# A graph network's node rows, multiplied by the layer matrices where they are made instead of where they are summed

**Profiler page.** The page is one execution under the profiler, slowest core; times in us unless marked ns, Lnnn a source line. Parts: engine busy times, 40 slices in busy tenths (PEclk is TensorE's granted clock), DMA queues, the critical chain, the costliest instruction groups (busy, mean ns, idle before and its releaser), DMA issues.

```text
span 5807.6 us, 105416 instructions
## 1 busy us (share of the span) xinstructions
PE 4723.5 (81%) x17414; PEld 2236.8 (39%) x17415; DVE 3100.3 (53%) x8522; ACT 2429.4 (42%) x6372; POOL 2765.5 (48%) x3491
## 2 busy tenths in 40 slices
PE   2103677899999557789999899999999999999998
PEld 1101223344444113344555444444444444444444
DVE  7862122334444112234444377777777777777776
ACT  0251012334545001112222266666666666666565
POOL 0246766555553677566554144444433333333332
PEclk9998778899999678899999999999999999999999
DMA  2125666666665666566666344344433343333333
GB/s 82 54 101 161 197 190 190 185 192 212 207 191 158 181 198 196 186 189 205 207 205 189 120 126 119 113 119 118 121 113 116 117 120 115 115 112 117 112 116 97
DMA packets 405451, 865.45 MB, mean 149 GB/s; under 512 B 59957, under 2 KB 167733, under 8 KB 405286
## 3 DMA queue, kind: packets, MB, share of 16 engines
q0 software_dynamic: 195840, 641.89, 37.5%
q1 hardware_dynamic: 209574, 223.17, 11.9%
HBM read 762.10 MB, written 102.72 MB: 149 GB/s over the span
## 4 chain that ended last, share of the span: by engine, by line
PE 39%; issue 18%; DVE 12%; DVEq 7%; ACT 7%; POOL 6%; ACTq 5%; DMA 3%; POOLq 2%; SPq 0%
PE bank L1181 11%; PE bank L1146 11%; POOL ring L518 5%; DVEq L1031 3%; PE bank L1278 3%; PE bank L1196 3%; ACT dense_w L721 3%; ACT hB L710 3%; DVE hA L1039 2%; ACTq L707 2%; DMA ring<-tab_d,idx 2%; DVEq L1041 2%; DVE hA L1025 2%; PE bank L1223 2%; PE bank L1173 2%
## 5 line engine op out<-in xcount | busy, mean ns | idle before, releaser
L518 POOL DMA_INDIRECT ring<-tab_d,idx x1568 | 1572.5, 1003 | 967.3 <-PE bank L1146 501.2
L1278 PE MATMUL bank<-dense_w,oh 128*128 128x512 f32 x3520 | 1621.8, 604 | 64.5 <-DVE dense_w L1048 63.9
L1146 PE MATMUL bank<-ring,ohp 128*128 x3904 | 1060.9, 433 | 700.2 <-POOLq L530 700.2
L484 POOL DMA_INDIRECT ring<-up_d,idx x880 | 879.6, 1000 | 497.1 <-POOL idx L480 348.4
L721 ACT ACTIVATE dense_w<-hA,hC 128x128 f32<-128x128 f32 x2640 | 819.8, 389 | 655.2 <-DVE hA L1039 655.2
L1278 PEld LDWEIGHTS bank<-dense_w,oh 128*128 128x128 f32 x3520 | 634.8, 190 | 856.8 <-issue 669.4
L1146 PEld LDWEIGHTS bank<-ring,ohp 128*128 x3904 | 415.9, 107 | 1326.4 <-issue 988.8
L929 DVE TENSOR_TENSOR ohp<-iota_w,dst_f 128x512 f32 x392 | 265.5, 693 | 933.5 <-PE bank L1146 929.5
L1181 PE MATMUL bank<-dense_w,AT 128*128 128x512 f32 x1568 | 689.3, 593 | 0.0
L480 POOL COPY idx<-src_i 128x2 int32 x440 | 80.6, 183 | 1063.0 <-DVE dense_w L1048 973.2
L1025 DVE SCALAR_TENSOR_TENSOR hA<-ring,hC,hB 128x128 f32<-128x128 f32 x880 | 270.6, 349 | 491.2 <-ACT hB L710 426.9
(11 more groups left out here) (165 smaller groups left out, 4443.5 us busy)
## 6 DMA issues: line engine op xcount, KB each, us to landing
hC<-hid_d SPq DMA_DIRECT2D x440, 64.0 KB, 2.0
tab_d<-tout SPq DMA_DIRECT2D x98, 256.0 KB, 2.1
tw<-tab_d SPq DMA_DIRECT2D x98, 256.0 KB, 2.8
ring<-tab_d,idx POOLq DMA_INDIRECT x1568, 3.8
hid_d<-hC SPq DMA_DIRECT2D x98, 256.0 KB, 4.1
ring<-up_d,idx POOLq DMA_INDIRECT x880, 3.4
r_d<-r SPq DMA_DIRECT2D x49, 256.0 KB, 4.6
r0w<-r_d SPq DMA_DIRECT2D x49, 256.0 KB, 2.7
```

The lines of the kernel that those rows point to most:

```text
L484: g_.indirect_dma_start(ring_v[:, b, k, :], None, table, bass.IndirectOffsetOnAxis(idx_t[:, b, k:k + 1], 0)).then_inc(S["got"][b], 16)
L518: g_.indirect_dma_start(ring_h[:, b, k, :], None, table, bass.IndirectOffsetOnAxis(idx_b[:, b, k:k + 1], 0)).then_inc(S["got"][b], 16)
L1146: ins = pe.matmul(bank[0][:, :], ohp_b[:, bass.ds(at, 1), k, :].rearrange("p b n -> p (b n)"), ring_b[:, bass.ds(slot, 1), k, h, :].rearra ...
L1278: ins = pe.matmul(bank[h][:, :], oh[:, b, k, :], msg[:, b, k, h, :], start=False, stop=False, skip_group_check=True)
```

**Starting point.**

| what | before |
|---|---|
| time, median of 3 | 5808.46 us |
| profiled execution, its time | 5809.47 us |
| span, first to last instruction | 5807.6 us |
| mean granted TensorE clock | 0.947 |
| PE busy | 4723.5 us (81%) |
| DVE (VectorE) busy | 3100.3 us (53%) |
| ACT (ScalarE) busy | 2429.4 us (42%) |
| POOL (GpSimd) busy | 2765.5 us (48%) |

**Computes.**

```python
dst = (6250 * uniform ** 2.0)            # sorted
h = relu(layernorm(x))
# first network: two graph layers, then a projection
def gcn_conv(x, row, col, W, b):         # edges and one self loop per node
    xw = x @ W
    deg = segment_sum(1, col)
    norm = rsqrt(deg)[row] * rsqrt(deg)[col]
    return segment_sum(norm[:, None] * xw[row], col) + b
h = layernorm(h) * g0 + be0
h = relu(gcn_conv(h, row, col, W0, b0) + h @ lw0.T + lb0);  first = h
h = layernorm(h) * g1 + be1
h = relu(gcn_conv(h, row, col, W1, b1) + h @ lw1.T + lb1)
x = x + (first + h) @ pw.T + pb
# second network: a radial network per edge, messages, sum by dst
h = relu(layernorm(x)); s0, s1 = h[:, :128] @ W_up0, h[:, 128:] x W_up1
t = silu(silu(silu(edge_feats @ W1m) @ W2m) @ W3m)       # 64 wide
tpw = t @ W4m
out = x + linear(segment_sum(products(tpw, s0[src], s1[src], edge_attrs), dst))
```

**Patch.** The table of a layer now holds the rows already multiplied by that layer's convolution matrix, and a second array `hl_d` holds the rows times the loop matrix plus bias. So the norm stage gets transposes and two products per tile, software-pipelined by one pair, and so does the second norm in layer 0. In the layers the self rows are added by two products with a 16-bit identity, and a window's sum is only scaled and added to its row of `hl_d`. The radial network moves from layer 0 to layer 1. The degree one-hots read 16-bit operands with the eight tiles innermost, and the work on ranges and bounds moves behind them; the bound of a table's size now takes the largest column norm of the matrix, from squares of the weights summed on TensorE ahead of the degree count.

```diff
 # degree one-hots, VectorE
+            ve.tensor_copy(iota_t[:, :, :], iota[:, :].unsqueeze(2).broadcast_to([P, P, 8]))
-                    ve.tensor_tensor(ohl[:, b, :, :], iota[:, :].unsqueeze(1).broadcast_to([P, 8, P]),
-                                     lo_f[:, at].unsqueeze(2).broadcast_to([P, 8, P]), ALU.is_equal)
+                    ve.tensor_tensor(ohl[:, b, :, :], iota_t[:, :, :], lo_f[:, at].unsqueeze(1).broadcast_to([P, P, 8]),
+                                     ALU.is_equal)
...
 # TensorE, ahead of the degree count
+            for L in range(2):
+                pe.wait_ge(sq_ready, L + 1)
+                for i in range(KC):
+                    ins = pe.matmul(bank[7 - 2 * L][:, :], ones, wsq[:, i, :], start=(i == 0), stop=(i == KC - 1))
+                ins.then_inc(sq_sum, 1)
...
 # norm stage, TensorE
+            def turn_tiles(base, j, bs):
+                for b in bs:
+                    pe.wait_ge(n_g, base + 1 + b)
...
+                    for i in range(4):
+                        ins = pe.transpose(bank[b][:, i * P:(i + 1) * P], t32[:, b, i * P:(i + 1) * P], ident[:, :])
+                    ins.then_inc(n_tr, 1)
+            def project_tiles(base, j, bs):
+                for b in bs:
+                    pe.wait_ge(n_ht, base + 1 + b)
...
+                    for i in range(4):
+                        pe.matmul(bank[2 + b][:, :], AT[:, b * 4 + i, :], W["W0"][:, i, :], start=(i == 0), stop=(i == 3))
+                    for i in range(4):
+                        ins = pe.matmul(bank[4 + b][:, :], AT[:, b * 4 + i, :], W["lw0"][:, i, :], start=(i == 0),
+                                        stop=(i == 3))
+                    ins.then_inc(n_mm, 1)
+            def node_tiles(j):
+                turn_tiles(j * 2, j, (0, 1))
+                project_tiles(j * 2, j, (0, 1))
...
 # norm stage, ScalarE
+            def table_tiles(base, j, bs):
                 for b in bs:
-                    ac.wait_ge(n_t32, base + 1 + b)
+                    ac.wait_ge(n_tr, base + 1 + b)
...
+                    ac.copy(AT[:, b * 4:b * 4 + 4, :],
+                            bank[b][:, :].rearrange("p (c n) -> p c n", c=4)).then_inc(n_ht, 1)
+                for b in bs:
+                    ac.wait_ge(n_mm, base + 1 + b)
                     after(ac, t_st[b], j, 16)
-                    ac.copy(tout[:, b, 0:D], t32[:, b, :]).then_inc(n_hi, 1)
-            looped(ac, lambda j: norm_tiles(j * 2, j, (0, 1)), NW // 2)
+                    ac.mul(tout[:, b, 0:D], bank[2 + b][:, :], col(dup[:, 0, :], base + b)).then_inc(n_hi, 1)
+            with ac.Fori(2, NW // 2) as j:
+                norm_tiles(j * 2, j, (0, 1))
+                table_tiles(j * 2 - 2, j - 1, (0, 1))
...
 # norm stage, VectorE (its loop: norm_tiles of j, then table_tiles of j-1)
+            def table_tiles(base, j, bs):
                 for b in bs:
+                    ve.wait_ge(n_hi, base + 1 + b)
+                    ve.scalar_tensor_tensor(out=tout[:, b, D:], in0=bank[2 + b][:, :], scalar=col(dup[:, 0, :], base + b),
+                                            in1=tout[:, b, 0:D], op0=ALU.mult, op1=ALU.subtract).then_inc(n_out, 1)
+                    after(ve, hl_st[b], j, 16)
+                    ve.tensor_tensor(hl_out[b][:, :], bank[4 + b][:, :], bia["b0"][:, :], ALU.add).then_inc(n_hl, 1)
...
 # layers, TensorE: self rows in edge_sum, order of the stages
-                    touch(bank[0][:, :], D, True)
+                    pe.wait_ge(S["self_in"], (w + 1) * 16)
+                    pe.matmul(bank[0][:, :], ident_h[:, :], tw[:, 0:D], start=True, stop=False, skip_group_check=True)
+                    pe.matmul(bank[0][:, :], ident_h[:, :], tw[:, D:], start=False, stop=False,
+                              skip_group_check=True).then_inc(S["self_used"], 1)
...
                 if L == 0:
-                    peeled(pe, [(2, layer2), (0, edge_sum), (1, turn), (3, layer3), (2, dense), (0, layer1),
-                                (4, lambda w: None)])
+                    peeled(pe, [(0, edge_sum), (1, turn), (1, dense)])
+                else:
+                    peeled(pe, [(2, layer2), (0, edge_sum), (1, turn_xs), (3, layer3), (2, turn_h), (1, project), (2, up),
+                                (0, layer1), (4, lambda w: None)])
                     pe.wait_ge(a3, NG // 4)
-                else:
-                    peeled(pe, [(0, edge_sum), (1, turn), (2, dense), (3, turn_xs), (4, project), (5, turn_h), (6, up)])
...
 # layers, VectorE: a window's result
+                    ve.scalar_tensor_tensor(out=yb[:, :], in0=bank[0][:, :], scalar=col(dse[:, L, :], w), in1=hlw[:, :],
+                                            op0=ALU.mult, op1=ALU.add).then_inc(S["y_read"], 1)
...
                 if L == 0:
-                    peeled(ve, [(0, onehots), (2, copy_at), (1, self_rows), (3, add_bias), (3, second_norm)])
+                    peeled(ve, [(1, layer_out), (0, onehots), (2, low), (1, second_norm)])
                 else:
-                    peeled(ve, [(0, onehots), (2, copy_at), (1, self_rows), (3, add_bias), (3, project_in), (5, residual)])
+                    peeled(ve, [(1, layer_out), (0, onehots), (1, project_in), (2, residual)])
```

More of the change, by code:

```diff
@@ L110, in build @@
         dst_i, hi_i, lo_i = (t.bitcast(I32) for t in early[0:3])
-        hi_f, lo_f = early[3:5]
+        hi_f, lo_f = (t[:, 0:NT // 2].bitcast(BF16) for t in early[3:5])
+        wsq = ring[:, 6144:8192].rearrange("p (c n) -> p c n", c=KC)
         dst_g = ring[0:NG // 4, 5 * NT:5 * NT + 1024].bitcast(I32)
-        ohl = sb("ohl", [P, 2, 8, P], BF16)
-        ohh = sb("ohh", [P, 2, 8, NW], BF16)
+        ohl = sb("ohl", [P, 2, P, 8], BF16)
+        ohh = sb("ohh", [P, 2, NW, 8], BF16)
+        iota_t = ring[:, 4992:4992 + P * 4].bitcast(BF16).rearrange("p (n t) -> p n t", t=8)
         ext = sb("ext", [NG // 4, 2, 4])
@@ L196, in build @@
             s("norm_std2"), s("norm_scale2"), s("norm_table_scaled"), s("norm_table_ready"))
-        n_g, n_t32, n_hi = s("norm_times_g"), s("norm_table_f32"), s("norm_table_high")
+        n_g, n_hi, n_tr, n_ht, n_mm, n_hl = (s("norm_affine_ready"), s("norm_table_high"), s("norm_turned"),
+                                             s("norm_transposed"), s("norm_projected"), s("norm_loop_ready"))
+        hl_st = [s(f"loop0_stored{i}") for i in range(2)]
+        sq_ready, sq_sum, nrm_max, nrm_root = (s("squares_ready"), s("squares_summed"), s("column_norm_ready"),
+                                               s("column_norm_root"))
         def peeled(eng, stages):
@@ L340, in store_table, with load_tail @@
                     sp.dma_start(tab_d[0][bass.ds((j * 2 + b) * P, P), :], tout[:, b, :]).then_inc(t_st[b], 16)
-            load_x(0)
-            with sp.Fori(0, NW // 2 - 1) as j:
-                load_x(j + 1)
+                    sp.wait_ge(n_hl, j * 2 + 1 + b)
+                    sp.dma_start(hl_d[0][bass.ds((j * 2 + b) * P, P), :], hl_out[b][:, :]).then_inc(hl_st[b], 16)
+            def load_tail():
+                sp.wait_ge(n_h, NW - 2)
+                sp.dma_start(xin[0:TAIL, 0, :], a["x"][N - TAIL:N, :]).then_inc(x_in[0], 16)
+            load_x(0)
+            sp.wait_ge(s_rcol, 1)
+            sp.dma_start(rng_d, rcol_i[:, :]).then_inc(s_rst, 16)
+            sp.wait_ge(s_rst, 16)
+            sp.dma_start(rng[:, :], rng_d.rearrange("(o w) k -> o (w k)", o=1).broadcast_to([P, 2 * NW])).then_inc(s_rld, 16)
+            load_x(1)
+            with sp.Fori(0, NW // 2 - 2) as j:
+                load_x(j + 2)
                 store_table(j)
-            sp.wait_ge(n_h, NW - 2)
-            sp.dma_start(xin[0:TAIL, 0, :], a["x"][N - TAIL:N, :]).then_inc(x_in[0], 16)
+            load_tail()
+            store_table(NW // 2 - 2)
             store_table(NW // 2 - 1)
@@ L350, in _, with load_self, load_hl @@
             sp.dma_start(tab_d[0][(NW - 1) * P:, :], tout[:, 0, :]).then_inc(t_st[0], 16)
-            sp.wait_ge(t_st[0], 16 * (NW // 2 + 1))
-            sp.wait_ge(t_st[1], 16 * (NW // 2))
+            sp.wait_ge(n_hl, NW)
+            sp.dma_start(hl_d[0][(NW - 1) * P:, :], hl_out[0][:, :]).then_inc(hl_st[0], 16)
+            for b in range(2):
+                sp.wait_ge(t_st[b], 16 * (NW // 2 + 1 - b))
+                sp.wait_ge(hl_st[b], 16 * (NW // 2 + 1 - b))
             for L in range(2):
                 S = G[L]
-                def self_rows(w, S=S, L=L):
-                    after(sp, S["self_done"], w)
+                def load_self(w, S=S, L=L):
+                    after(sp, S["self_used"], w)
                     sp.dma_start(tw[:, :], rows(tab_d[L], w)).then_inc(S["self_in"], 16)
+                def load_hl(w, S=S, L=L):
+                    after(sp, S["y_read"], w)
+                    sp.dma_start(hlw[:, :], rows(hl_d[L], w)).then_inc(S["hl_in"], 16)
                 def store_r(w, S=S):
@@ L366, in store_tab, with store_hl @@
                 def store_tab(w, S=S):
```

(161 more changed lines are left out.)

164 lines of the change are left out of this document (56 added, 108 removed).

**Outcome.** The kernel now needs 6.4% more time.

The changed kernel takes 6182.95 us (median of 8, 6173.94 to 6188.39) against 5809.04 us before (median of 8): a ratio of 1.064, 95% interval 1.0629 to 1.0652. It is slower by 374 us; 5880 us was forecast, with 6010 as the upper end. The profiled execution has a span of 6179.4 us and a mean granted clock of 0.913 (0.947 before).

The account below looks back on a forecast made before the run. It took the norm stage's products as serial with normalisation, layer 0 as bound first by gather issue, later by full TensorE. Terms +410 - 190 - 90 - 60 = +70 gave 5880 us, range 5750 to 6010, chance 0.65 slower.

Parts of the forecast that it names:

- Products in series with the normalisation: Norm stage: eight added fp32 products per tile run in series with normalisation; 24 us a pair at full clock, 27 taken, +410 us.
- Layer 0 relieved: Layer 0: TensorE loses the radial network and four transposes per tile, 6.5 us; -190 us in all.
- the first third: Layer 0's first third: bound by gather issue (39.64 us busy of 50, PE 28.04), so less TensorE work buys nothing there.
- a longer chain: Layer 0, later, where TensorE is full: the new chain through the second norm ahead of the transposes takes back half.
- Layer 1, -90 us: Layer 1: TensorE's dense work lost against radial network gained per tile leaves the layer 90 us shorter.
- Layer 1 loses 8.4 us of dense work and gains 5.7 us of radial network per tile: Layer 1: the count of TensorE work per tile given as the ground for -90 us.
- Degrees, -60 us: Degree one-hots: 1207 + 550 ns per step falls to 1.0 us over 98 steps, -72 us, about 10 back, -60.
- The sums of squares ahead: Degree count: sums of squares of the weights stand ahead of it on TensorE and cost about 10 us.

**Why the prediction was wrong.**

The forecast had the direction, and three of its four terms came near; the time lay 173 us outside its range because of one term, layer 1, which missed by 343 us.

The main cause of the slowdown is the order in which the engines wait, at two places. In the norm stage the matrix products stand in series with the normalisation: the stage went from 264.4 to 636.1 us, and with ScalarE's transposed copies put ahead of the normalisation and its evictions behind it, it fell to 397.8 us. In layer 1, ScalarE waits in the second radial activation, and SyncE in the load of edge features, for things late in TensorE's round, while TensorE waits for what stands behind them: layer 1 went from 1439.7 to 1692.9 us, and with that activation last and the self rows loaded first it fell to 1345.3 us. With these three orders and the same instructions the kernel took 5595.34 us, 0.9633 of the time before. The added work costs the norm stage 134 us even so (398.3 us for 264.4), and the two layers give back more (207 and 94 us). So the moved and added work by itself is not what made the kernel slower.

- **Products in series with the normalisation, 27 us a pair, +410 us: the mechanism right, the size a little off.** Measured were 25.04 us a pair and +371.7 us, and with the copies moved ahead a pair took 15.34 us. The size was off in two places. I took some 3 us a pair for a lowered clock; only the first four products behind TensorE's pause were slower, 5.31 us where the later ones took 3.60, so 1.7 us a pair. And the stage before took 264.4 us, not the 252 of 24.5 pairs.
- **Layer 0 relieved, -190 us: near, in part by luck.** The forecast took 6.5 us of TensorE's work out of each of 49 windows (319 us), let the first third buy nothing and a longer chain take half back; that gives some 105 to 160 us, and no step leads to 190. Layer 0 lost 203.6 us: TensorE's busy time fell by 271 us (1207.5 to 936.2) and its idle time rose by 67 us. With the radial network put back into it, layer 0 took 1457 us for 1231, so that move is its whole gain.
- **Layer 1, -90 us: wrong, it gained 253.2 us.** The step that failed was "Layer 1 loses 8.4 us of dense work and gains 5.7 us of radial network per tile". It counts TensorE's work and puts new waits at nothing, as if TensorE stayed as full as it was late in layer 1 before. The prediction walks the new order for the norm stage, engine by engine, but not for layer 1. There TensorE's idle time went from 246.5 to 484.1 us. The second radial activation, ahead of the square root on ScalarE, waits for TensorE to read the old activation behind the edge sums; with it moved last in the round, layer 1 fell by 170.7 us. The self rows' load stood behind a load that waits for the end of TensorE's round; with it first, layer 1 fell by 116 us. With both moves and the norm stage's new order, layer 1 took 1345.3 us, 94 us less than before: TensorE's idle time was back at 247.7 us and its busy time was 1097.3 us, 95 us below the 1192.5 of before. So about 95 us is the price of the work without the waits. That the forecast had 90 is in part luck: 8.4 less 5.7 us make 132 us in 49 windows, nothing says how they become 90, and the two products for the self rows, 38 us in all, are not in it.
- **Degrees, -60 us: near, but one step was wrong; it gave -41.6 us.** The forecast took the count to be bound by VectorE's two compares. They fell as forecast, the 1024-element one from 1207 to 691 ns and the 392-element one from 550 to 356 ns; at the 0.89 us that a step takes where nothing holds it, 98 steps would take 87 us (an estimate), 69 less than the 156.7 us before, for the 72 that I took. But the one-hot products spanned 104.6 us, 52 less: in every second step VectorE now waits for TensorE, whose products of a step take 0.92 us where they took 0.51. The sums of squares ahead cost about 4 us of the 10 forecast for them; the bounds that now stand behind the count, which the forecast had not counted, cost 6.6 us.

The Trainium skill, VectorE: DVE Perf Modes, section "The perf-mode tier table (the rule you actually need)", gives `tensor_tensor` twice the rate on bf16 in SBUF that it has on fp32; the trace agrees: from the 392-element to the 1024-element compare an element costs 1.04 ns before and 0.53 ns after. The Trainium skill, Trainium Architecture — The Big Picture, section "Inside one NeuronCore", says that each engine has its own instruction stream and that they meet only through semaphores; the trace agrees, with a square root whose input was ready at 3220.86 us and which began at 3228.36 us, behind an instruction of ScalarE's own stream that waited for TensorE.

**What to carry to other kernels.**

When stages are moved between loops or a pipeline is made shallower, write down for each engine, in the order of its program, what every wait of a round hangs on, and compare it with the round of the engine that must stay full: an instruction that waits for something late in that round may not stand ahead of one that the round needs early. The engine that issues the loads (SyncE here) is one of them: its load of edge features waited for the end of TensorE's round, and the load of the self rows behind it came late with it. Counting the work of the busiest engine gives the time only after this walk has shown that the engine can stay busy; here the same instructions took 6182.95 or 5595.34 us by order alone.

**What the runs showed of the hardware.**

**A pause of TensorE cost more than its length.** Windows of layer 1 after the change, around the second relu's wait (TensorE idle from 3226.35 to 3229.99 us):

```profile
3227.00:3230.00 3.00, 0.01 (x1) 0.01 (x1) 0.68 (x3) 2.50 (x5) 2.13 (x4) 1.00 0.68 188
...
3232.00:3234.00 2.00, 2.00 (x3) 0.72 (x3) 1.75 (x3) 1.29 (x3) 0.00 (x0) 0.50 0.57 164
```

Behind the pause the granted clock fell to 0.50, which is 1.2 of the 2.4 GHz, and was back at 1.00 from 3236 to 3240 us, with TensorE busy all the time. The projection's products stand in that stretch. Their group in layer 1, with the change and with the three orders, where the pause is gone:

```profile
L1282 PE MATMUL bank<-dense_w,xT 128*128 128x512 f32 x392 | 253.0, 806 | 0.9 <-ACT xT L687 0.9
...
L1288 PE MATMUL bank<-dense_w,xT 128*128 128x512 f32 x392 | 178.5, 598 | 0.9 <-ACT xT L693 0.9
```

That is 74.5 us of the 111.6 us by which TensorE's busy time in layer 1 fell with the three orders, with the same instructions.

**The degree count ran at half the clock after the change; by these records the clock is not what slowed its products.** Windows of the kernel after:

```profile
56.00:60.00 4.00, 3.24 (x31) 2.69 (x30) 3.44 (x8) 0.00 (x0) 0.00 (x0) 1.00 0.00 0
60.00:64.00 4.00, 3.38 (x32) 2.69 (x31) 3.42 (x8) 0.00 (x0) 0.00 (x0) 0.52 0.00 0
```

The granted clock fell at about 60 us and was 0.50 from 64 us to the end of the count. TensorE had done the fp32 products of the squares from 42 us on and was from 55 us on at products of 49 columns, which fill 43.40 of 50 us in the records (100 to 150 us). Before the change products of the same size, 15.96 of 50 us, were recorded with a clock of 1.00, with almost no TensorE work ahead of them. Products and compares in order of time, after; the last row is from before:

```profile
57.27 1.83 PE L1163 MATMUL bank<-ohh,ohl 128*128 128x49 bf16 x16 [0.44 <-DVE ohh L842]
...
60.53 0.69 DVE L840 TENSOR_TENSOR ohl<-ring 128x1024 bf16<-128x1024 bf16 x1 [0.29 <-PE bank L1163]
...
61.42 0.69 DVE L840 TENSOR_TENSOR ohl<-ring 128x1024 bf16<-128x1024 bf16 x1
...
61.55 1.83 PE L1163 MATMUL bank<-ohh,ohl 128*128 128x49 bf16 x16 [0.31 <-DVE ohh L842]
...
101.20 0.51 PE L1113 MATMUL bank<-ohh,ohl 128*128 128x49 bf16 x8 [1.10 <-DVE ohh L833]
```

Sixteen products took 1.83 us in the window that was recorded with 1.00 and the same in the one with 0.52, where eight took 0.51 us before. A step of VectorE took 0.89 us (60.53 to 61.42) and the next one, with its wait for TensorE, 1.25 us. What changed for the products is that both operands now have the eight tiles innermost, so that TensorE reads them with a step of eight elements; that this is what slows them was not tried alone and is not shown.

**Two waits of one round hid each other in part.** With the wait for the relu gone, the one for the self rows rose from 96.2 to 153.0 us, and taking both away was worth 347.6 us where the single ones had given 170.7 and 116.
